# Quantised feed-forward layer: gate products ahead of up products, gating beside the up products

**Profile.** The page is one execution under the profiler, slowest core; times in us unless marked ns, Lnnn a source line. Parts: engine busy times, 40 slices in busy tenths (PEclk is TensorE's granted clock), DMA queues, the critical chain, the costliest instruction groups (busy, mean ns, idle before and its releaser), DMA issues. The chain is left out here.

```text
span 1313.0 us, 21216 instructions
## 1 busy us (share of the span) xinstructions
PE 1035.5 (79%) x7125; PEld 907.3 (69%) x7125; DVE 846.7 (64%) x1694; ACT 543.1 (41%) x897; POOL 306.6 (23%) x475
## 2 busy tenths in 40 slices
PE   6588898888489997720019958899999996899998
PEld 5466776666368885720019955799999995788888
DVE  5367776664567775798867774566666655767653
ACT  3255655554334445986533341333333332322221
POOL 4222221210176000007900021222222212212110
PEclk9699998898779998965559979899999997999999
DMA  6754443451123224605220030000000002000000
GB/s 177 201 138 118 106 109 92 121 176 35 74 81 121 90 93 160 217 32 211 77 104 0 0 117 0 1 1 0 0 0 0 0 1 72 1 33 17 16 32 33
DMA packets 46312, 93.85 MB, mean 71 GB/s; under 512 B 6208, under 2 KB 24640, under 8 KB 44080
## 3 DMA queue, kind: packets, MB, share of 16 engines
q1 hardware_dynamic: 45648, 90.98, 22.4%
q0 software_dynamic: 608, 2.15, 0.6%
HBM read 57.35 MB, written 33.23 MB: 69 GB/s over the span
## 5 line engine op out<-in xcount | busy, mean ns | idle before, releaser
L39 PE MATMUL bank<-f_xt_hi,f_w_hi 128*128 128x512 f32 x320 | 129.4, 404 | 7.4 <-DVE f_xt_lo L2192 6.0
L41 PE MATMUL bank<-f_xt_hi,f_w_lo 128*128 128x512 f32 x320 | 127.5, 398 | 0.0
L40 PE MATMUL bank<-f_xt_lo,f_w_hi 128*128 128x512 f32 x320 | 127.3, 398 | 0.0
L1503 PE MATMUL bank<-ident,f_small 128*128 128x128 f32 x5 | 1.9, 405 | 122.0 <-DVE f_small L1978 81.4
L2249 ACT ACTIVATE f_h<-bank,f_b 128x512 f32<-128x512 f32 x64 | 43.4, 690 | 129.9 <-PE bank L41 80.8
L1659 DVE TENSOR_REDUCE f_amax<-bank 128x512 f32 (+1 forms) x96 | 64.8, 688 | 48.6 <-ACT f_hid L1702 28.2
L659 DVE TENSOR_REDUCE a_maxima<-bank 128x4 f32<-128x308 f32 x128 | 60.5, 473 | 49.5 <-PE bank L732 49.2
L593 ACT ACTIVATE a_prob<-bank 77x512 f32<-77x512 f32 x128 | 72.7, 592 | 37.1 <-PE bank L757 36.4
L1503 PEld LDWEIGHTS bank<-ident,f_small 128*128 128x128 f32 x5 | 0.7, 163 | 123.4 <-DVE f_small L1978 81.7
L732 PEld LDWEIGHTS bank<-a_kb,a_stack 96*128 96x128 f32 x256 | 42.3, 207 | 57.6 <-DVE a_maxima L659 26.0
L732 PE MATMUL bank<-a_kb,a_stack 96*128 96x156 f32 x256 | 60.6, 321 | 25.7 <-DMA a_kb<-a_keys 18.6
(11 more groups left out here) (259 smaller groups left out, 3307.3 us busy)
## 6 DMA issues: line engine op xcount, KB each, us to landing
u_spill<-f_ubuf SPq DMA_DIRECT2D x48, 256.0 KB, 2.0
a_stack<-a_queries SPq DMA_DIRECT2D x16, 512.0 KB, 4.9
f_uback<-u_spill SPq DMA_DIRECT2D x10, 768.0 KB, 4.2
f_mats<-in_low_steps SPq DMA_DIRECT2D x12, 512.0 KB, 4.8
f_first_u<-u_spill SPq DMA_DIRECT2D x6, 768.0 KB, 5.4
xres<-in_x SPq DMA_DIRECT2D x16, 256.0 KB, 4.4
a_queries<-a_q_hi SPq DMA_DIRECT2D x16, 256.0 KB, 2.7
a_queries<-a_q_lo SPq DMA_DIRECT2D x16, 256.0 KB, 3.0
```

Of the source, the lines that this page charges most:

```text
L39: nc.tensor.matmul(out, w_hi, m_hi, start=start, stop=False)
L40: nc.tensor.matmul(out, w_hi, m_lo, start=False, stop=False)
L41: return nc.tensor.matmul(out, w_lo, m_hi, start=False, stop=stop)
L1503: last = pe.transpose(T0[:, i * P:(i + 1) * P], column, ident[:])
```

**Timings so far.**

| | before |
|---|---|
| time, median of 3 runs (lowest to highest) | 1313.11 us (1309.15 to 1317.23) |
| profiled execution: its time / span of its trace | 1314.78 / 1313.0 us |
| busy: TensorE / VectorE / ScalarE / GpSimd | 1035.5 / 846.7 / 543.1 / 306.6 us |
| mean granted TensorE clock | 0.893 |
| first product tiles reduced | 368.7 us |
| 550 to 600 us (gating): TensorE, VectorE, ScalarE busy of 50 us; clock | 14.6, 46.6, 37.2; 0.64 |
| 606 to 640 us (multiply): the same of 34 us | 0.0, 34.0, 29.4; 0.50 |
| 695 to 770 us (down, then the next layer): the same of 75 us | 62.4, 57.7, 24.2; 0.95 |
| one ScalarE store of an up tile (128 x 512) | 0.598 us |

**Reference program.**

```python
def act_qdq(x):                      # one scale for the whole tensor
    scale = jnp.maximum(jnp.max(jnp.abs(x)) / 32767.0, 1e-12)
    return jnp.clip(jnp.round(x / scale), -32768.0, 32767.0) * scale
x = act_qdq(x)
up = act_qdq(x @ lpbq_dequant(w_up).T)        # 256 -> 768
gate = act_qdq(x @ lpbq_dequant(w_gate).T)
sig = fixed_qdq_u16(jax.nn.sigmoid(gate))     # steps of 1/65536
gate = act_qdq(gate * sig)
o = act_qdq(gate * up)
return o @ lpbq_dequant(w_down).T
```

**Change tried.** The first block makes the 48 gate products, then the 48 up products. Each group's turned and split tokens are sent to DRAM (`x_spill`) and brought back for the up products, except the last two groups, which are still there and come first. Beside the up products ScalarE rounds gates and takes sigmoids, and VectorE multiplies with `tensor_tensor_reduce`, which also gives the maximum, in 32 chunks of 768 columns. Token codes move from VectorE to ScalarE and GpSimd. Maxima of products are taken over two tiles at a time from SBUF, for the gates as maximum and minimum; a bank is free when ScalarE has stored it. The butterfly weights' first steps on GpSimd and their composing on TensorE and ScalarE stand in the multiply block, whose chunks are now 24 of 1024 columns, every fourth rounded on VectorE; their last products and last GpSimd steps stand in the down block.

```diff
...
+            CHUNKS_AT = [FIRST_CHUNK + i * (GATES - FIRST_CHUNK) // NG for i in range(NG)]
...
+                return [i for i in range(NG) if CHUNKS_AT[i] == u]
 
             block = ph.enter_context(nc.Block())
...
             @block.vector
             def _(dve):
...
-                    else:
-                        dve.wait_ge(stored, g * M + n + 1)
-                        dve.tensor_reduce(amax[:, n % 2, bass.ds(g, 1), n // 2], mm[n % 6][:, :], AX.X, ALU.max,
-                                          apply_absolute_value=True).then_inc(maxed, 1)
...
+                def up_max(u):
+                    dve.wait_ge(stored, GATES + u + 2)
+                    dve.tensor_reduce(amax[:, 1, u // FT, u % FT:u % FT + 2], ubuf[:, u % NU:u % NU + 2, :], AX.X,
+                                      ALU.max, apply_absolute_value=True).then_inc(u_maxed, 1)
+                def gate(i):
+                    dve.wait_ge(sig_ready, i + 1)
+                    dve.tensor_scalar(scode[:, i % 2, :], sig[:, i % 2, :], 65536.0, None,
+                                      ALU.mult).then_inc(scoded, 1)
+                    dve.wait_ge(scoded, i + 1)
+                    dve.tensor_tensor_reduce(out=gate_part(i), in0=gcode[:, i % 3, :], in1=scode[:, i % 2, :],
+                                             scale=-1.0, scalar=0.0, op0=ALU.mult, op1=ALU.max,
+                                             accum_out=cmax[:, i:i + 1]).then_inc(gated, 1)
...
+                            split(g + 1)
+                        m = g * FT + f
+                        if f % 2:
+                            dve.wait_ge(stored, m + 1)
+                            for side, op in enumerate((ALU.max, ALU.min)):
+                                dve.tensor_reduce(gmax[:, side, m - 1:m + 1], hid[:, f - 1:f + 1, g * GT:(g + 1) * GT],
+                                                  AX.X, op).then_inc(g_maxed, 1)
...
+                for u in range(GATES):
+                    if u % 2:
+                        up_max(u - 1)
+                    for i in chunks_after(u - 1):
+                        gate(i)
...
             @block.tensor
             def _(pe):
...
-                        if not (isinstance(g, int) and g == 0 and n < 6):
-                            pe.wait_ge(maxed, g * M + n - 5)
...
+                def product(net, m, f, par):
+                    if m >= 6:
+                        pe.wait_ge(stored, m - 5)
...
+                for g in range(G):
+                    pe.wait_ge(xt_split, (g + 1) * DC)
+                    for f in range(FT):
+                        if f == 1 and g + 1 < G:
+                            turn(g + 1)
+                        product(0, g * FT + f, f, g % 2)
+                for k, g in enumerate(ORDER):
+                    if k >= 2:
+                        pe.wait_ge(x_back[k % 2], 32 * (k // 2))
+                    for f in range(FT):
+                        product(1, GATES + k * FT + f, f, k % 2)
+                        if k == 0 and f == 1:
+                            pe.wait_ge(t_max, 1)
+                            spread_max(pe, 1, t_all)
...
             @block.scalar
             def _(act):
...
+                def encode(g):
+                    if g > 0:
...
+                    for t in range(GTT):
...
+                        last = act.activation(xcode[:, t, :], xres[:, n, :], ACT.Identity, bias=x_start[:, n:n + 1],
+                                              scale=x_step[:, n:n + 1])
+                    last.then_inc(x_coded, 1)
...
+                def gate_code(i):
+                    if i >= 3:
+                        act.wait_ge(gated, i - 2)
+                    act.activation(gcode[:, i % 3, :], gate_part(i), ACT.Identity,
+                                   scale=codes[:, SG:SG + 1]).then_inc(gcoded, 1)
...
+                def sigmoid(i):
+                    act.wait_ge(gcoded, i + 1)
+                    if i >= 2:
+                        act.wait_ge(scoded, i - 1)
+                    act.activation(sig[:, i % 2, :], gcode[:, i % 3, :], ACT.Sigmoid,
+                                   scale=scales[:, SG:SG + 1]).then_inc(sig_ready, 1)
...
+                for g in range(G):
+                    for f in range(FT):
+                        if f == 1 and g + 1 < G:
+                            turned(g + 1)
+                        if f == 3 and g + 2 < G:
+                            encode(g + 2)
+                        act.wait_ge(prods, g * FT + f + 1)
+                        act.activation(hid[:, f, g * GT:(g + 1) * GT], mm[(g * FT + f) % 6][:, :],
+                                       ACT.Copy).then_inc(stored, 1)
...
+                for u in range(GATES):
+                    m = GATES + u
+                    act.wait_ge(prods, m + 1)
+                    if u >= NU:
+                        act.wait_ge(u_sent[u % NU], 16 * (u // NU))
+                        act.wait_ge(u_maxed, (u - NU) // 2 + 1)
+                    act.activation(ubuf[:, u % NU, :], mm[m % 6][:, :], ACT.Copy).then_inc(stored, 1)
+                    if u == FIRST_CHUNK - 1:
+                        act.wait_ge(t_scale, 5)
...
+                    for i in chunks_after(u):
+                        if i + 1 < NG:
+                            gate_code(i + 1)
+                        sigmoid(i)
...
+            @block.gpsimd
+            def _(pool):
+                for g in range(G):
+                    pool.wait_ge(x_coded, g + 1)
...
+                    pool.tensor_copy(xn, xcode).then_inc(x_float, 1)
...
             @block.sync
             def _(sp):
...
+                for g in range(G - 2):
+                    sp.wait_ge(xt_split, (g + 1) * DC)
+                    for part, tile in enumerate((xt_hi, xt_lo)):
+                        sp.dma_start(x_dram[g, part], tile[:, g % 2, :, :].bitcast(F32)).then_inc(x_saved[g % 2], 16)
+                for u in range(GATES):
+                    k, f = u // FT, u % FT
+                    if f == 0 and 1 <= k < G - 1:
...
+                        sp.wait_ge(prods, GATES + k * FT)
+                        if k == 1:
+                            for par in range(2):
+                                sp.wait_ge(x_saved[par], 16 * (G - 2))
+                        g, par = ORDER[k + 1], (k + 1) % 2
+                        for part, tile in enumerate((xt_hi, xt_lo)):
+                            sp.dma_start(tile[:, par, :, :].bitcast(F32), x_dram[g, part]).then_inc(x_back[par], 16)
+                    sp.wait_ge(stored, GATES + u + 1)
+                    g = ORDER[k]
+                    sp.dma_start(env["u_dram"][:, f, g * GT:(g + 1) * GT], ubuf[:, u % NU, :]).then_inc(u_sent[u % NU], 16)
...
+        NCH = 24
         CW = FT * NT * P // NCH
...
             @block.scalar
             def _(act):
...
                 def chunk(i):
                     if i >= 2:
...
+                        act.wait_ge(multiplied, i - 1)
+                    if i % 4 != 1:
+                        u_code(i)
+                    act.activation(gcode[:, i % 2, :], part(i), ACT.Identity, scale=minus[:, 0:1]).then_inc(g2coded, 1)
...
                 for i in range(NCH):
                     chunk(i)
-                    if 1 <= i < LOW:
...
+                    if i >= 4 and i % 4 < 2:
+                        composed(i // 4, i % 2)
+                for net in range(2):
+                    composed(LOW - 1, net)
+            @block.gpsimd
+            def _(pool):
...
+                    for i in range(TOP):
+                        top_stage(pool, z[:, :, cols], z_own[:], z_pair[:], 1, i, z_mul, z_add, half * TOP + i)
 
             @block.vector
             def _(dve):
...
                 for i in range(NCH):
+                    if i % 4 == 1:
+                        dve.wait_ge(u_coded, i // 4 + 1)
                     dve.wait_ge(g2coded, i + 1)
                     dve.tensor_tensor(part(i), gcode[:, i % 2, :], ucode[:, i % 2, :],
                                       ALU.mult).then_inc(multiplied, 1)
+                    if i % 4 == 0:
+                        if i > 0:
+                            dve.wait_ge(multiplied, i)
+                        dve.wait_ge(u_back[(i + 1) % NR], 16 * ((i + 1) // NR + 1))
+                        dve.tensor_scalar(ucode[:, (i + 1) % 2, :], ubuf[(i + 1) % NR][:], codes[:, SU:SU + 1], None,
+                                          ALU.mult).then_inc(u_coded, 1)
                     if i > 0:
...
+                        o_max(i - 1)
+                o_max(NCH - 1)
...
+            UNITS = [("y", 2 * k) for k in range(HT // 2)] + [("bias", 0)] + [("z", 2 * k) for k in range(HT // 2)]
+            @block.gpsimd
+            def _(pool):
+                pool.wait_ge(unit_out, HT // 2 + 1)
+                for n, (c0, c1) in enumerate(((0, D // 2), (D // 2, D + 1))):
+                    for i in range(TOP):
```

(135 more changed lines are left out.)

285 lines of the change are left out of this document (123 added, 162 removed).

**Outcome.** Change in run time: -3.1%.

| | before | changed |
|---|---|---|
| time, median (lowest to highest), 4 runs each | 1315.17 us (1309.15 to 1326.67) | 1276.15 us (1268.67 to 1281.17) |
| profiled execution: its time / span of its trace | 1314.78 / 1313.0 us | 1273.82 / 1271.9 us |

The ratio is 0.9689, 95% interval 0.9604 to 0.9773: 39 us less by the medians. 1253 us, range 1226 to 1284, had been forecast.

The account below looks back on a forecast made before the run. The prediction took TensorE to bound the products, and VectorE and ScalarE to set the pace in gating and multiply. Its terms, 1313 - 62 - 10 + 10, gave 1251 us; it predicted 1253 us, range 1226 to 1284.

Parts of the forecast that it names:

- the gate half is bound by TensorE and ends 74 us behind 368 us: First half of the products: needs about 74 us from 368 us on, with VectorE's two maxima per pair of tiles just fitting.
- gating leaves TensorE nearly idle before the change: Gating and multiply before the change: TensorE nearly idle, VectorE and ScalarE setting the pace.
- the up half with the gating takes 94 us, ScalarE first: Up products beside gating: TensorE about 64 us, ScalarE about 83, VectorE about 78; 94 us with waits, gating ending 62 us earlier.
- VectorE fits beside it by the combined instruction: Up half: product with maximum inside about 0.95 us, against 1.75 us each for product and maximum before; VectorE about 78 us.
- multiply 72 us, 10 less than before: Multiply: GpSimd's butterfly work moves behind, composing moves in; ScalarE about 60 us, VectorE 63, more transfers; about 72 us.
- down projection 10 us more: Down projection: last weight products on TensorE and GpSimd beside VectorE, together about 10 us more.
- The sum: Whole kernel: 1313 - 62 - 10 + 10 = 1251 us, for gating, multiply and down projection.
- The way to a slower kernel: Up half over 150 us by two-pass instruction and half clock, GpSimd contention besides: about 1330 us; chance of slower 0.04.

**Why the prediction was right, and where its sum was not.**

The main cause of the measured gain is that gating now runs beside the up products. With the gating put behind them again, and all the rest of the change left in, that stretch grew from 85.3 to 123.4 us and the kernel took 1310.2 us, 0.992 of the kernel before, where the change as it is has 0.969. That is 38 of the 69.9 us by which the stretch from the maximum of x to the end of gating fell; most of the other 32 us lie in a gating that takes 56 us without composing and with the combined instruction, where it took 83. What the change gives back, 21 us in the two blocks behind, goes with GpSimd's arithmetic, which was put beside VectorE instructions that read both inputs from SBUF: without it the multiply took 71.5 us instead of 84.7, and the down block 85.7 instead of 98.0.

- **Forecast: the gate half is bound by TensorE and ends 74 us behind 368 us.** It held. From the maximum of x to that of the gates the changed kernel takes 96.8 us, 23 of which lie ahead of the first product's store (the weights are turned there, which isn't changed), and TensorE was busy for 73.1 of the 73.4 us that follow.
- **Forecast: gating leaves TensorE nearly idle before the change.** That was misread, as it is so in the multiply alone (0.5 of 81.9 us). In the gating TensorE composed weights for 38.2 of 83.2 us, with 12.4 us of ScalarE's stores. Moving the composing away is a part of what the change does to that stretch.
- **Forecast: the up half with the gating takes 94 us, ScalarE first.** The mechanism held, the size was too high: 85.3 us. ScalarE was the pacemaker and busy for 77.3 us, not 83, because its instructions follow each other more closely than they last (768 columns every 0.83 us, 512 from a bank every 0.5). The allowance of some 11 us for the scale and for waits between ScalarE and VectorE was 8.0 us: ScalarE waited 3 us, VectorE and the end of the block took 3.8 us behind its last store, and the rest is short gaps. Gating ended 69.9 us earlier from the maximum of x, 62 had been forecast.
- **Forecast: VectorE fits beside it by the combined instruction.** It did, narrowly. With product and maximum as two instructions VectorE was busy for 105.4 us and the stretch took 109.9 us, 24.6 more. In the kernel before, the same instruction alone brought 9.1 us of that block, since ScalarE, which composes there too, was next (66.0 of 74.1 us).
- **Forecast: multiply 72 us, 10 less than before.** This is the step that failed: 84.7 us, 2.8 more. One half of it held: before, the last up products came back late, behind a store of weights that waited for GpSimd, and VectorE sat idle for 20.2 us, 17.6 of them in that one wait; after, it was 7.8 us. But VectorE's busy time rose from 60.6 to 75.6 us, where 63 had been forecast. The forecast removed GpSimd's work on one set of weights from the block, counted VectorE's products at the undisturbed rate, and passed over the other set of steps that the change moves into it. The kernel before showed that there is a price, in products of 2.05 us on average where those of the gating, of the same shape, took 1.75; 24 products at 0.30 us more would be 7 us, an estimate, and it cost 13.2. GpSimd's twelve steps made 24 products 0.51 us longer each and six roundings 0.45 us; without them VectorE was busy for 60.7 us and the block took 71.5 us, the forecast number.
- **Forecast: down projection 10 us more.** The direction held, the term was too small: 18.2 us. The forecast had one figure for two costs and took neither from a row. The block without the weight products took 7.9 us less, and without GpSimd's steps 12.3 us less; each alone is about the size of the 10 us that both were given. VectorE went from 59.0 to 76.0 us busy, and TensorE waited 9.6 us for its subtractions.
- **The sum.** Forecast -62 -10 +10 = -62 us. The stretches gave -69.9 +2.8 +18.2 = -48.9 us in the two traces; the medians, in which the stretch ahead of the layer scatters by 9 us between runs of the same code, gave -39. The time fell in the range, which is 58 us wide, 23 us over the forecast and 8 us under its upper end. The multiply and the down block came out 21 us over their terms. The contention with GpSimd, 13.2 us in the one and 12.3 in the other by the two runs without its steps, is enough to fill both; the gating, 8 us better than its term, hid a part of it, and that is luck.
- **The way to a slower kernel**, a combined instruction of two passes with TensorE at half clock, didn't occur. The instruction took 1.04 us for 768 columns, its read of the maximum included, and the granted clock was 0.95 in the stretch.

The rule behind the omission stands in the Trainium skill, page "SBUF — State Buffer", section "Who interferes with whom": a VectorE instruction with two SBUF inputs contends with GpSimd instructions that read SBUF, `tensor_scalar` can when it runs in a two-port mode, and `tensor_reduce` on trn2 never does. The traces agree with it form by form. Without and with GpSimd's steps beside it in the multiply, the product took 1.22 and 1.73 us, the rounding (`tensor_scalar`) 0.75 and 1.20, and the maximum (`tensor_reduce`) 1.21 both times. By that rule the blocks that GpSimd's steps were moved into are costly neighbours, as both hold many such instructions.

**What to carry to other kernels.**

Work that waits for a global maximum can run beside the half of the matmuls whose result it doesn't need; 38 us came from this here. Add up each engine's work in the shared stretch first: here a saving of 28 us on VectorE was worth 25 us where VectorE would otherwise have set the pace, and 9 us in the kernel before, where ScalarE was nearly as busy. When work is moved to an idle GpSimd, look at what VectorE does in that stretch by form of instruction, not by busy share, and look for a stretch of the trace in which the two already overlap: here it showed the contention, though at about half of what it came to cost.

**What the runs showed of the hardware.**

- A product with its maximum in one instruction costs 0.959 us for 768 columns and 0.083 us for the read of the maximum, the plain product 0.959: the maximum is almost free. With 1536 columns it took 1.758 us, the product alone 1.748. As an instruction of its own the maximum took 0.953 us for 768 columns and 1.745 for 1536.
- ScalarE's instructions overlap: those of 768 columns last 0.93 us and start every 0.83 us, stores of 512 columns from a bank last 0.58 to 0.60 us and the next starts after 0.5. Code and sigmoid together take 1.67 us for 768 columns and 3.1 for 1536, so halving the chunks costs about 0.25 us for every 1536 columns, an estimated 4 us in all.
- GpSimd loses too: its additions over 1024 columns took 3.00 us beside the multiply's products and 2.39 us beside the products stage of the kernel before, where VectorE's work was mostly maxima read from banks.
